# Loads of 128 rows issued as two DMAs of unequal row counts, in a pairwise bilinear kernel

### Which function is being tuned?

```python
def reference(r_inputs, L0_rec_W):        # (2048, 32, 64), (496, 64, 64)
    idx_i, idx_j = np.triu_indices(32, k=1)
    vi = r_inputs[:, idx_i, :]
    vj = r_inputs[:, idx_j, :]
    vidots = jnp.einsum('bpd,pde->bpe', vi, L0_rec_W)
    return vidots * vj                    # (2048, 496, 64)
```

### What was edited?

Each of the loads of tiles 8 to 15 is issued as two DMAs instead of one: rows 0 to 119 and 120 to 127 for even tiles, rows 0 to 103 and 104 to 127 for odd tiles. Each of the two adds 16 to the semaphore of the buffer, so the wait for these tiles is for 16 + 32 = 48. Source, destination and bytes stay as they were, and so do the loads of tiles 0 to 7 and all stores.

```diff
+ROWS_APART = ((0, 120, ROWS), (0, 104, ROWS))
...
+assert TILES <= 2 * X_BUFS
...
+            def load_x_apart(tile):
+                cuts = ROWS_APART[tile % 2]
+                for lo, hi in zip(cuts, cuts[1:]):
+                    sp.dma_start(x_sb[lo:hi, tile % X_BUFS, D:],
+                                 x[tile, lo:hi, :]).then_inc(x_loaded[tile % X_BUFS], 16)
...
                 if (tile + 1) % X_BATCH == 0:
                     for later in range(tile + 1 - X_BATCH + X_BUFS, min(tile + 1 + X_BUFS, TILES)):
-                        load_x(later)
+                        load_x_apart(later)
...
-                        pe.wait_ge(x_loaded[tile % X_BUFS], 16 * (tile // X_BUFS + 1))
+                        pe.wait_ge(x_loaded[tile % X_BUFS], 16 if tile < X_BUFS else 48)
```

### Where does the old version spend its time?

How to read it: one execution, slowest core, us unless ns; L and a number is a source line. 1 busy time by engine, 2 the same in 40 slices (tenths; PEclk the granted TensorE clock), 3 DMA queues, 4 the chain that set the end, 5 groups by cost and what they waited for, 6 DMA issues and landing times.

```text
span 691.9 us, 9909 instructions
## 1 busy us (share of the span) xinstructions
PE 545.6 (79%) x3904; PEld 340.0 (49%) x3904; DVE 472.8 (68%) x816; ACT 178.7 (26%) x192; POOL 274.2 (40%) x183
## 2 busy tenths in 40 slices
PE   5709888888874888888884788888888888888880
PEld 3506555555542555554552555555554554555540
DVE  2418777777764778677773677778677777778671
ACT  3202322323221223222321222323222323232210
POOL 1404543444441444444442435344444434344540
PEclk9858999999997999999999899999999999999995
DMA  8999999999999999999999999999999999999995
GB/s 346 422 433 426 430 429 428 430 429 428 430 406 425 429 422 423 417 416 413 413 403 413 400 423 425 414 416 421 414 400 412 422 416 412 418 405 424 413 414 248
DMA packets 22077, 285.57 MB, mean 413 GB/s; under 512 B 2448, under 2 KB 2448, under 8 KB 2960
## 3 DMA queue, kind: packets, MB, share of 16 engines
q1 hardware_dynamic: 22032, 284.96, 97.9%
HBM read 24.90 MB, written 260.05 MB: 412 GB/s over the span
## 4 chain that ended last, share of the span: by engine, by line
DMA 58%; DVE 18%; PE 14%; issue 6%; POOL 1%; ACT 1%; DVEq 0%; ACTq 0%; SPq 0%
DMA y<-ring 57%; DVE ring L265 18%; PE psum L191 13%; POOL ring L282 1%; DMA x_sb<-x 1%; ACT ring L248 0%; PE psum L176 0%; DVEq L230 0%; ACT L240 0%; ACT x_t L240 0%; DVEq L86 0%; DVEq L223 0%; ACTq L230 0%; SPq L148 0%; ACTq L223 0%
## 5 line engine op out<-in xcount | busy, mean ns | idle before, releaser
L265 DVE TENSOR_TENSOR ring<-psum,x_sb 128x256 f32<-128x256 f32 (+15 forms) x816 | 472.8, 649 | 205.1 <-PE psum L191 106.9
L191 PE MATMUL psum<-w_sb,x_t 64*128 64x512 f32 (+7 forms) x2880 | 501.6, 484 | 106.7 <-DVE ring L265 100.2
L282 POOL TENSOR_TENSOR ring<-ring,x_sb 128x1024 f32<-128x1024 f32 (+5 forms) x176 | 273.0, 1567 | 397.7 <-ACT ring L248 397.7
L191 PEld LDWEIGHTS psum<-w_sb,x_t 64*128 64x128 f32 x2880 | 300.9, 189 | 260.6 <-DVE ring L265 179.5
L248 ACT COPY ring<-psum 128x1024 f32<-128x1024 f32 x112 | 113.4, 1013 | 446.6 <-PE psum L191 440.2
L240 ACT COPY x_t<-psum 128x768 f32<-128x768 f32 (+1 forms) x79 | 67.4, 853 | 37.9 <-PE psum L176 37.9
L176 PEld LDWEIGHTS psum<-ident,x_sb 64*128 64x128 f32 x1024 | 40.8, 141 | 72.8 <-DVE ring L265 61.8
L176 PE MATMUL psum<-ident,x_sb 64*128 64x64 f32 x1024 | 49.7, 232 | 21.3 <-DVE ring L265 9.9
L240 ACT ACT_TABLE_LOAD x1 | 1.3, 1283 | 6.5 <-PE psum L176 6.5
L272 POOL MEMSET x_sb<- 128x512 f32 x1 | 0.5, 531 | 0.0
L271 POOL MEMSET ident<- 128x128 f32 x1 | 0.2, 205 | 0.3 <-POOLq L297 0.3
## 6 DMA issues: line engine op xcount, KB each, us to landing
y<-ring SPq DMA_DIRECT2D x128, 1984.0 KB, 13.3
x_sb<-x SPq DMA_DIRECT2D x15, 1024.0 KB, 20.8
w_sb<-w SPq DMA_DIRECT2D x4, 1024.0 KB, 12.4
w_sb<-w SPq DMA_DIRECT2D x2, 1280.0 KB, 20.1
w_sb<-w SPq DMA_DIRECT2D x1, 768.0 KB, 7.7
x_sb<-x SPq DMA_DIRECT2D x1, 544.0 KB, 4.4
w_sb<-w SPq DMA_DIRECT2D x1, 512.0 KB, 5.6
x_sb<-x SPq DMA_DIRECT2D x1, 480.0 KB, 6.3
```

Source lines behind the costliest of these rows:

```text
L191: product = nc.tensor.matmul(in_psum(slot, lo, hi), x_t[rows, LEFT[lo] + 1 - h, :], w_sb[rows, col:col + (hi - lo) * D], start=True, stop= ...
L265: last = nc.vector.tensor_tensor(in_ring(lo, hi), in_psum(n % SLOTS, lo, hi), right_factors(tile, lo, hi), ALU.mult)
L282: last = nc.gpsimd.tensor_tensor(in_ring(lo, hi), in_ring(lo, hi), right_factors(tile, lo, hi), ALU.mult)
```

### How fast was the old version?

| | before |
|---|---|
| time, median of 3 runs (lowest, highest) | 693.25 us (692.79, 693.66) |
| the profiled execution: its own time, span | 693.93 us, 691.9 us |
| TensorE matmul, busy | 545.6 us (79%) |
| VectorE, busy | 472.8 us (68%) |
| GpSimd, busy | 274.2 us (40%) |
| ScalarE, busy | 178.7 us (26%) |
| bytes moved, mean rate | 285.57 MB, 413 GB/s |
| chain that ended last | DMA 58%, VectorE 18%, TensorE 14%, issue 6% |

### What happened to the run time?

The edit cost 2.1% of the run time.

| | before | after |
|---|---|---|
| time, median (lowest, highest) | 693.45 us (692.79, 693.66) | 707.86 us (707.42, 709.61) |
| ratio to before, 95% interval | | 1.0214 (1.0195 to 1.0233) |
| the profiled execution: own time, span | 693.93 us, 691.9 us | 707.42 us, 705.4 us |
| bytes moved, mean rate | 285.57 MB, 413 GB/s | 285.57 MB, 405 GB/s |

The change costs 14.4 us. The page of the kernel after shows where, in its 40 slices of 17.6 us: granted clock of TensorE, share of the DMA engines, GB/s.

The account below looks back on a forecast made before the run. Transfers were taken as the bound, with one late engine holding up the rest. From 693.2 us, up to 13 us returned less 3.7 us for the first engines, some 9 to 10 us, gave 684 us, range 676 to 697.

Parts of the forecast that it names:

- The bound: Transfers bound the kernel where the change acts: 16 DMA engines busy throughout, 429 GB/s from 60 to 185 us, 415 later.
- The late engine is the last one, late by its instructions: One engine fetching 0.61 MB of instructions has 3.4% more to do; assumed the last, which the change relieves of x.
- the gain of 13 us: The stretch of about 400 us at 415 GB/s returns up to 13 us if the last engine is late.
- A packet costs the same wherever it goes: Rows moved between engines in the late loads were all priced at 429 / 16 = 26.8 GB/s for an engine.
- the added rows of the first engines: First eight engines take 19 rows instead of 16 per pair of late tiles: 0.10 MB more, 3.7 us.
- the strongest way to slower: Late engine among the first eight, or none late; added rows on the path: 697 us; slower by over 0.2%: 0.22.
- The additional issues cost nothing: Four more issues per batch take 5.1 us on SyncE's queue; about 13 us of stores in flight, so nothing counted.

### Why was the prediction wrong?

The forecast was 684 us with a range of 676 to 697 and 68% for faster; the kernel took 707.9 us, 14.4 us slower, outside the range.

**The main cause.** The two row groups of each load put several DMA engines on one write port of SBUF, so the packets that bring x take longer, and the engine that sets the pace of the kernel comes through each of the two batches of loads some 7 us later, 6.83 + 6.89 = 13.7 us together. The packets of 8 KB took 309 ns before and 507 and 574 ns (medians of the two batches) after. The cleanest proof is a pair of kernels whose late loads bring only 64 rows over 16 engines: into partitions 32 to 95 the packets took 309 ns and the kernel 682.75 us, into partitions 0 to 63 they took 632 ns and 686.67 us. So the partitions of a DMA decide how long its packets take, at the same bytes and the same number of engines; that it is a port which they share is the explanation that fits, and no trace names a port. With full loads as two DMAs of 64 rows, every engine with its usual 8 rows, the kernel took 704.3 us against 693.55: most of the loss, with no change in any engine's share. The Trainium skill, "DMA: Bandwidth & Descriptors", section "The descriptor swizzle", says that a transfer of 128 partitions is dealt out so that each engine writes one port; the 309 ns of the loads before agree.

**The bound: right.** Transfers set the pace, and late in the kernel one engine does. The landings show it: before the change each store of 2.03 MB takes this engine 4.91 us and the fastest ones 4.71 us, until it is about 5 us behind the next and the ring of four makes all wait. 2.03 MB in 4.71 us are 431 GB/s and in 4.91 us 414, which are the rates of 429 early and 415 later that the forecast started from.

**The late engine is the last one, late by its instructions: wrong in both.** The forecast took the engine that fetches instructions to be the last of the sixteen because 0.61 MB of instructions are 3.4% of an engine's 17.8 MB, the same as the loss of rate (14 of 429 GB/s are in fact 3.3%). That agreement was chance. With rows 32 to 83 in each late load, which leaves three engines without x, the kernel took 683.1 us, no less than the 682.75 us with rows 32 to 95 on all sixteen; the late engine landed 210.06 us into the run, with the thirteen that had x, while the three had landed by 199.96. After the change itself, the engine without late x landed the first store behind the first batch at 200.12 us and the late one at 221.51. So the gain of 13 us did not come at all.

The instructions don't explain the lateness either. In the kernel before, nine instruction packets of 16 KB lie between 90 and 180 us and between 235 and 345 us, each of 0.88 us or more. The late engine landed a store every 4.8 to 5.0 us in these stretches, with or without such a packet in between, so it fetched none of them. Its own packets are longer: from 90 to 185 us 2,421 of the stores' 2,561 packets took 589 to 599 ns, and 132 took 600 to 699 ns with a median of 615. With one exception none of these 132 runs beside another of them, so they are one engine's, and eight of them for each store make the difference between 4.71 and 4.91 us. Why this engine's packets are longer stays open.

**A packet costs the same wherever it goes: wrong, and this decided the sign.** Every term of the sum counted rows at a fixed rate of 26.8 GB/s for an engine. The step that priced the added rows of the first engines at 3.7 us assumed it, and so did the strongest way to slower, 697 us. The rate per engine fell to 8,192 B / 507 ns = 16.2 GB/s and 14.3 GB/s (8,192 / 574). The large DMAs alone, in which no engine has more rows than before, took 700.2 us against 693.4.

**The additional issues cost nothing: right.** Each late load as two DMAs of all 128 rows, split by columns, took 693.5 us against 693.4, with 1,088 packets more than the change has.

**How the loss divides.** Of 14.4 us, 6.8 come with the large DMAs alone (5.6 in the profiled execution of that kernel, whose four times spread over 2.2 us), and the rest, about 7.6, when the small ones of 8 and 24 rows are added. These both put several engines on few partitions and add rows to the first engines; how much belongs to which was not separated.

### What carries over to other kernels?

Keep DMAs into SBUF at all 128 partitions when the DMA engines set the pace (of the narrower ranges tried here, rows 32 to 95 and 32 to 83 kept packets of 309 ns, and rows 0 to 63 did not); to split one, split its columns, which changed the time by 0.1 us here, within the noise, where splitting the same loads into two halves of the rows cost 10.7 us. A window in which the DMA share is 1.0 and the GB/s have fallen is the mark of slow packets, and then packets are to be compared by their duration. Before relieving an engine, find out which one is late: a sum that fits is not an identification.

### What was unexpected in the hardware?

- The cost of a row depends on which partitions share its DMA: 8 KB in 309 ns or in 632 ns, at the same count of engines and the same bytes.
- DMAs of few rows seem to be worse still: with those of 8 and 24 rows beside the large ones, 40 packets of x in the first batch took over 650 ns, against 3 without them. The kernels with one DMA to a load of 128 or 64 rows have 8 to 24 such packets, so this sign is a weak one.
- One of the engines is 4% slower than the fastest (4.91 against 4.71 us for each store, packets of 615 against 592 ns) and sets the time almost alone. How much later it lands behind the two batches, compared with before, gives the time of five kernels: +13.7 us for a measured +14.4 (the change), +10.1 for +10.7 (two DMAs of 64 rows), -7.2 for -6.9 (rows 0 to 63 alone), -11.0 for -10.8 (rows 32 to 95 alone), -11.0 for -10.5 (rows 32 to 83 alone). For the large DMAs alone it gives +5.3, where the median is +6.8 and the profiled execution, to which the landings belong, +5.6. The Trainium skill, "DMA: Bandwidth & Descriptors", section "Latency and other measured facts", says that engines 7 and 15 are usually slower, with a guess at a cause that concerns DMAs issued by GpSimd. All DMAs of this kernel are issued by SyncE, and its late engine is not among the three that have no x when a load has 52 rows; whether it is engine 7 no run here shows.
